# Attention: score stacks of 128 rows, zero rows on the query side, and the transposed maxima in the bank of the projections

**Profile.** One profiled execution on the slowest core, in us unless ns is written; L12 is line 12 of the kernel. 1 busy time (PEld: TensorE's weight loads), 2 busy tenths in 40 slices (PEclk: granted clock), 3 DMA queues, 4 the chain that ended last, 5 costly groups with the idle time before them and its releaser, 6 DMA issues. The chain is left out here.

```text
span 3473.3 us, 54977 instructions
## 1 busy us (share of the span) xinstructions
PE 2296.9 (66%) x14052; PEld 1530.2 (44%) x14053; DVE 2008.6 (58%) x5723; ACT 1127.6 (32%) x2153; POOL 1417.8 (41%) x1431
## 2 busy tenths in 40 slices
PE   3383888888888944840399997038884309999910
PEld 1271344444444413740288886013332308888810
DVE  7764777777776657565033366348996902335642
ACT  2121555555555531220144443001110204444400
POOL 0011211112211100102777777746662077777674
PEclk9695788788887677955699998559996559999955
DMA  3701222222222100010355564100001015565522
GB/s 92 259 0 22 63 61 60 57 55 57 64 56 57 44 11 1 0 76 17 94 166 167 159 168 131 51 19 0 0 0 76 0 53 163 167 169 157 162 63 82
DMA packets 335841, 269.07 MB, mean 77 GB/s; under 512 B 42188, under 2 KB 309394, under 8 KB 335250
## 3 DMA queue, kind: packets, MB, share of 16 engines
q1 hardware_dynamic: 201618, 150.67, 15.4%
q0 software_dynamic: 32768, 67.17, 6.4%
q10 hardware_dynamic: 101376, 50.34, 6.0%
HBM read 141.22 MB, written 125.83 MB: 77 GB/s over the span
## 5 line engine op out<-in xcount | busy, mean ns | idle before, releaser
L1134 DVE TENSOR_REDUCE att_maxima<-all_psum 128x2 f32<-128x512 f32 x512 | 350.1, 685 | 223.0 <-PE all_psum L791 206.7
L1517 POOL DMA_INDIRECT slots_x<-moe_b_x_scaled,moe_b_pos x256 | 250.2, 977 | 229.4 <-POOLq L1236 151.7
L1517 POOL DMA_INDIRECT slots_x<-moe_a_x_scaled,moe_a_pos x256 | 250.5, 979 | 217.2 <-POOLq L1236 139.5
L921 ACT ACTIVATE att_exps<-all_psum 128x512 f32<-128x512 f32 x512 | 291.5, 586 | 114.8 <-PE all_psum L779 112.3
L1528 POOL DMA_INDIRECT moe_b_gathered<-slots_y,moe_b_pos x256 | 247.3, 966 | 87.4 <-issue 78.9
L1528 POOL DMA_INDIRECT moe_a_gathered<-slots_y,moe_a_pos x256 | 247.1, 965 | 87.4 <-issue 79.0
L1685 DVE TENSOR_SCALAR moe_a_lin<-all_psum 128x512 f32<-128x512 f32 x96 | 66.4, 691 | 328.1 <-ACT moe_a_act_glu L1638 327.7
L1685 DVE TENSOR_SCALAR moe_b_lin<-all_psum 128x512 f32<-128x512 f32 x96 | 66.4, 691 | 327.8 <-ACT moe_b_act_glu L1638 327.4
L779 PE MATMUL all_psum<-att_q_stack,att_k_stack 75*128 75x256 bf16 x1024 | 227.3, 316 | 39.8 <-DMA att_q_stack<-att_maxima_parts 36.9
L791 PE MATMUL all_psum<-att_k_stack,att_q_stack 72*128 72x256 bf16 x1024 | 236.0, 319 | 22.1 <-DMA att_q_stack<-att_parts 11.4
L803 PE MATMUL all_psum<-att_exps,att_v_and_one 128*32 128x256 f32 x2048 | 190.5, 449 | 19.6 <-ACT att_attended_T L932 19.2
(11 more groups left out here) (498 smaller groups left out, 5347.7 us busy)
## 6 DMA issues: line engine op xcount, KB each, us to landing
slots_x<-zeros SPq DMA_DIRECT2D x48, 512.0 KB, 7.0
moe_a_slot_x<-slots_x SPq DMA_DIRECT2D x96, 256.0 KB
slots_y<-moe_a_slot_y ACTq DMA_DIRECT2D x96, 256.0 KB
moe_b_slot_x<-slots_x SPq DMA_DIRECT2D x96, 256.0 KB
slots_y<-moe_b_slot_y ACTq DMA_DIRECT2D x96, 256.0 KB
att_k_stack<-att_parts SPq DMA_DIRECT2D x192, 96.0 KB
att_parts<-att_qk_parts SPq DMA_DIRECT2D x64, 192.0 KB
att_q_stack<-att_parts SPq DMA_DIRECT2D x128, 64.0 KB
```

The source lines that it names most:

```text
L921: act.activation(probs[:, c % RING, :], bank[B_ATT[c % 2]], ACT.Exp, scale=float(1.0 / np.sqrt(DH))).then_inc(exp_ready, 1)
L1134: dve.tensor_reduce(maxima[:, qt, CH * pair:CH * (pair + 1)], bank[B_MAX[c % 2]].rearrange("p (h k) -> p h k", h=CH), AXX, ALU.max).then_i ...
L1517: pool.indirect_dma_start(out=slots_x, out_offset=bass.IndirectOffsetOnAxis(ap=pos[:, t, k:k + 1], axis=0), in_=xs_all[:, t, :], in_offset ...
```

**Starting point.**

| | us |
|---|---|
| median of 3 runs (3506.76 to 3532.86) | 3530.0 |
| the profiled execution | 3475.11 |
| its span | 3473.3 |
| PE (TensorE) busy | 2296.9 (66%) |
| DVE (VectorE) busy | 2008.6 (58%) |
| ACT (ScalarE) busy | 1127.6 (32%) |
| POOL (GpSimd) busy | 1417.8 (41%) |

**Reference program.**

```python
# L0 attention: 32 batches, 256 tokens, 16 heads of 8
kv = _ln(x, kvn_w, kvn_b) @ kv_w + kv_b
q = (_ln(x, qn_w, qn_b) @ q_w + q_b)          # both to (b, 16, 256, 8)
q = _rotary(q, x, rh_w, rh_b); k = _rotary(k, x, rh_w, rh_b)
qn = _ln(q, ln_w, ln_b); kn = _ln(k, ln_w, ln_b)
scores = jnp.einsum('bhqd,bhkd->bhqk', qn, kn) / np.sqrt(8)
attn = jax.nn.softmax(scores, axis=-1)
a = jnp.einsum('bhqk,bhkd->bhqd', attn, v)
return a.transpose(0, 2, 1, 3).reshape(b, c, dims) @ out_w + out_b
```

**Patch.** Both stacks get 128 rows. On the query side the rows beyond the 72 are zero, and three of them take the maxima later, through one more DMA a half stack; the key side has ones there. The maxima matmul contracts all 128 rows, as the attending one does. The transposed maxima go to bank 1, and the order of chunks and waits around the shared banks moves.

```diff
-        stack_q = [sb(f"q_stack{u}", [KR, H * SEQ], BF16) for u in range(2)]
-        stack_k = [sb(f"k_stack{u}", [KR, H * SEQ], BF16) for u in range(2)]
+        stack_q = [sb(f"q_stack{u}", [P, H * SEQ], BF16) for u in range(2)]
+        stack_k = [sb(f"k_stack{u}", [P, H * SEQ], BF16) for u in range(2)]
...
-        W_LOADS, STACK_DMAS = 18, 3 + 5
+        W_LOADS, STACK_DMAS = 18, 3 + 5 + 1
...
+                sp.dma_start(stack_q[v][NINE * DH:KR, cols].rearrange("r (a n) -> r a n", n=4 * D),
+                             core.zeros[0:PARTS, :, :].bitcast(BF16).rearrange("r a d -> r (a d)").unsqueeze(1)
+                             .broadcast_to([PARTS, HH * SEQ // (4 * D), 4 * D])).then_inc(stacked[v][half], 16)
...
 # TensorE: maxima_chunk
-                                     stack_q[u][0:rows, h * SEQ + qt * P:h * SEQ + (qt + 1) * P],
-                                     stack_k[u][0:rows, h * SEQ:(h + 1) * SEQ], start=True, stop=True)
+                                     stack_q[u][:, h * SEQ + qt * P:h * SEQ + (qt + 1) * P],
+                                     stack_k[u][:, h * SEQ:(h + 1) * SEQ], start=True, stop=True)
...
 # x_to_T
-                wait(pe, mrest_ready, min(2 * (b - 3) + 2, 2 * NB) if isinstance(b, int) else 2 * (b - 3) + 2)
+                wait(pe, attT_ready, b - 4)
...
 # project, t == 0
+                    wait(pe, mrest_ready, 2 * (b - 3) + 2)
                     wait(pe, x_ready, b - 4)
...
 # attended_to_T
-                wait(pe, mrest_ready, min(2 * b + 5, 2 * NB) if isinstance(b, int) else 2 * b + 5)
+                wait(pe, xT_ready, min(b + 5, NB) if isinstance(b, int) else b + 5)
...
 # output
-                wait(pe, proj_ready, BT * (min(b + 4, NB) if isinstance(b, int) else b + 4))
+                wait(pe, mrest_ready, min(2 * b + 5, 2 * NB) if isinstance(b, int) else 2 * b + 5)
...
 # maxima_to_T
                 if half == 0:
-                    wait(pe, mrest_ready, 2 * b)
-                    wait(pe, xT_ready, min(b + 3, NB) if isinstance(b, int) else b + 3)
+                    wait(pe, proj_ready, BT * (min(b + 3, NB) if isinstance(b, int) else b + 3))
                 else:
-                    wait(pe, xT_ready, min(b + 3, NB) if isinstance(b, int) else b + 3)
-                    wait(pe, attT_ready, b - 1)
+                    wait(pe, x_ready, b - 1)
                 for t in range(BT):
-                    last = pe.transpose(bank[B_X][0:HH, t * P:(t + 1) * P], maxima[:, t, half * HH:(half + 1) * HH],
+                    last = pe.transpose(bank[B_PROJ][0:HH, t * P:(t + 1) * P], maxima[:, t, half * HH:(half + 1) * HH],
...
 # TensorE: chunk of each piece of a step
-                    if attend and c == 1:
+                    if project_ and c == 1:
+                        x_to_T(i + 3)
+                    if attend and c == 2:
                         maxima_to_T(i, 1)
-                    if project_ and c == 3:
-                        x_to_T(i + 3)
...
-                    if maxima_ and c == 10:
+                    if maxima_ and c == 9:
                         maxima_to_T(i + 1, 0)
-                    if finish and c == 12:
+                    if finish and c == 11:
                         attended_to_T(i - 1)
-                    if finish and c == 14:
+                    if finish and c == 13:
                         output(i - 1)
```

More of the change, by code:

```diff
@@ L787, in maxima_chunk @@
                 wait(pe, max_ready, NC * (i + 1) + c - 1)
-                rows = NINE * DH
                 for n in range(CH):
@@ L937, in negated1 @@
                 wait(act, max_moved[1 - v][half], of_parity(b - 1, 1 - v, PARTS))
-                act.activation(mpart[:, half, 0, :], bank[B_X][0:HH, 0:SEQ], ACT.Copy, scale=-1.0
+                act.activation(mpart[:, half, 0, :], bank[B_PROJ][0:HH, 0:SEQ], ACT.Copy, scale=-1.0
                                ).then_inc(mpart1_ready, 1)
@@ L948, in step @@
                         exps(i, u, c)
-                    if attend and c == 1:
-                        negated1(i, u, 1)
-                    if project_ and c == 3:
+                    if project_ and c == 1:
                         wait(act, xT_psum, i + 4)
                         act.activation(xT[:, :], bank[B_X][:, 0:BT * P], ACT.Copy).then_inc(xT_ready, 1)
+                    if attend and c == 2:
+                        negated1(i, u, 1)
                     if prepare and c == 3:
@@ L972, in step @@
                                        ).then_inc(part2_ready, 1)
+                    if attend and c == 9:
+                        attended(i, 0)
+                    if maxima_ and c == 9:
+                        negated1(i + 1, 1 - u, 0)
                     if maxima_ and c == 10:
[L974 to L977, removed]
                         negated2(i + 1, 0)
-                    if finish and c == 12:
+                    if finish and c == 11:
                         wait(act, attT_psum, i)
@@ L1027, in _ @@
                 dve.memset(stack_k[u][64:, :], 1.0)
+                dve.memset(stack_q[u][64:, :], 0.0)
                 dve.memset(v1[:, u, :, :, :], 0.0)
@@ L1076, in rotate @@
             def rotate(b, u):
-                wait(dve, proj_ready, BT * (b + 1))
                 wait(dve, rope_ready, b)
@@ L1087, in radius_term @@
             def radius_term(b, u):
+                wait(dve, proj_ready, BT * (b + 1))
                 prep.count = b * PREP_LINKS
@@ L1141, in negated1 @@
                 wait(dve, mpart3_ready, 2 * b + half)
-                dve.scalar_tensor_tensor(mrest[:, :], bank[B_X][0:HH, 0:SEQ], -1.0, mpart[:, half, 0, :], ALU.mult,
+                dve.scalar_tensor_tensor(mrest[:, :], bank[B_PROJ][0:HH, 0:SEQ], -1.0, mpart[:, half, 0, :], ALU.mult,
                                          ALU.subtract).then_inc(mrest_ready, 1)
@@ L1155, in step @@
                         normalise(i + 2)
-                    if attend and c == 1:
+                    if prepare and c == 1:
+                        scale_heads(i + 2)
+                    if attend and c == 2:
                         negated1(i, 1)
-                    if prepare and c == 2:
-                        scale_heads(i + 2)
-                    if attend and c == 3:
+                    if scale_ and c == 3:
+                        scale(i + 4)
+                    if attend and c == 4:
                         negated2(i, 1)
-                    if scale_ and c == 4:
-                        scale(i + 4)
                     if finish and c in (6, 9):
                         divide(i - 1, c // 3 - 2)
+                    if project_ and c == 7:
+                        radius_term(i + 3, 1 - u)
                     if project_ and c == 8:
                         rotate(i + 3, 1 - u)
-                    if project_ and c == 10:
-                        radius_term(i + 3, 1 - u)
-                    if maxima_ and c == 10:
+                    if maxima_ and c == 9:
                         negated1(i + 1, 0)
@@ L1173, in step @@
                         head_totals(i + 3)
+                    if maxima_ and c == 11:
+                        negated2(i + 1, 0)
                     if project_ and c == 12:
                         centre(i + 3)
-                    if maxima_ and c == 12:
-                        negated2(i + 1, 0)
                     if project_ and c == 14:
```

**After the run.** Run time went down by 3.4%.

The changed kernel takes 3384.77 us (median of 10 runs, 3378.61 to 3387.29) against 3509.48 us for the kernel before, measured beside it (10 runs, 3473.41 to 3532.86): ratio 0.9662, 95% interval 0.9633 to 0.9691. The profiled executions are 3475.11 us before and 3374.26 us after. The runs before spread over 59 us, those after over 9.

What follows compares the result with a forecast made beforehand. The prediction took TensorE, slowed by its low clock in attention, as the bound, with VectorE next. From 3530 us it took 100 for the clock and 15 for waits: 3415 us, between 3365 and 3505.

Steps and rivals of the forecast that it cites:

- TensorE sets the pace and its clock is the cost: Attention stage: TensorE busy 747 of 880 us, mean clock 0.79, about 370 us of it at the lower level.
- Busy time does not explain the low clock; the rows given to a matmul do: Attention: clock 0.50 though TensorE is fully busy for 2 us; matmuls on 72 or 75 rows count as less activity than 128.
- The extra rows cost nothing: Score matmuls: a matmul still streams 256 columns, so 128 rows add no column cost.
- 90 to 110 us from the clock: Attention: expected gain from full stacks holding the clock up, out of at most 148 us if all low stretches went.
- the order's 15 us: Attention: gain counted for the new order from 75 us of maxima waits in 32 batches, most hidden or passed to VectorE.
- VectorE limits a step at 22 to 23 us: Attention: VectorE, with 631 us of work and links between engines, becomes the next limit, some 22 to 23 us a batch.
- 15 us from waits that leave TensorE: End of a batch: earlier maxima and the new order take shared-bank waits off TensorE, counted as 15 us.
- 3490 us should the clock not move: Whole kernel: if the clock does not move, only the waits count and the time is near 3490 us.
- The rival forecast of a slower kernel: Attention: clock stays, later second-half maxima and one shared bank add 1 us wait a batch, 3562 us; slower by over 1%: 0.07.

**Why the prediction came out as it did.**

The main cause of the measured gain is TensorE's granted clock in the attention. It rises from 0.81 to 0.98 from 500 to 1100 us of the span, because score matmuls contract 128 rows and no longer 72 and 75; a batch then takes 24.5 us where it took 27.6, and over 31 batches that makes 95.8 of the 100.8 us between the profiled spans. The edit that shows it changes nothing but the rows: in the new order, 72 and 75 rows gave 3517.55 us at a clock of 0.67 and 128 rows gave 3384.77 us at 0.98. With the 128 rows alone, in the old order, the kernel took 3417.71 us against 3488.44, at a clock of 0.92. With the new order alone, on 72 and 75 rows, it was 1.0% slower than the kernel before (0.7% to 1.4%).

Step by step:

- *TensorE sets the pace and its clock is the cost: right.* The kernel before spent its steps at 0.76 and 0.87 in turn, and the longer step is the one with the lower clock (28.2 and 26.4 us). In the longest execution of the new order on 72 and 75 rows, steps that stayed at 1.2 GHz had no idle time on TensorE at all.
- *Busy time does not explain the low clock; the rows given to a matmul do: right, now shown.* The evidence offered for it was thin: a high busy share beside a low clock (93% at 0.60) is in part the low clock's own doing, since it draws matmuls out, and the stage it was compared with (80% at 0.90) runs f32 matmuls of other shapes. The runs decide it. 96 rows gave 0.90 and 3421.32 us, between the 0.67 of 72 and 75 rows and the 0.98 of 128 in the same order. With rows 96 to 127 zero in both operands the time was 3381.13 us and the clock 0.99, so what these rows hold does not matter. With the new order on 72 and 75 rows one whole step of 32.69 us had TensorE busy from end to end at 1.2 GHz; the changed kernel runs a whole step at 2.4 GHz with 18.87 us busy of 23.98. The Trainium skill (TensorE: Matmul & The Clock Gate, section "What's actually happening") ties the clock to how busy TensorE has recently been, and its section on HAM oscillation to waits. By busy time alone these two steps come out the wrong way round, and the waits do not explain the gain either: from 500 to 1100 us TensorE's longest was 1.3 us before and 1.6 us after, and it idled 4.2 us a batch before and 5.3 after. Here the measurement decides: in one order, the number of contraction rows set the mean clock.
- *The extra rows cost nothing: right.* The shortest score matmul of 256 columns takes 269 or 270 ns on 72 and 75 rows and 269 to 272 ns on 128. It shows a median of 273 ns on 96 and on 128 rows, and its weight load 98 ns on both. This agrees with the Trainium skill (TensorE: Matmul & The Clock Gate, section "LDWEIGHTS"), which has the load's time go by columns and not by contracted rows.
- *90 to 110 us from the clock, all given to the rows, and the order's 15 us added to it: total about right, split wrong.* Rows alone brought 71 us (3488.44 to 3417.71), and the new order another 37 us on top of them (3417.71 to the 3381.13 of the changed kernel with rows 96 to 127 zero on the key side too, which behaves like the changed one). Only about 10 us of that is the order's own: steps at the full clock take 24.0 to 24.5 us in the new order and 24.3 to 24.9 in the old. The rest goes with fewer low spells, 0.98 for 0.92. Nor do the terms add up as the forecast had them: rows alone take off 71 us, the order alone adds 29, and both together take off 107 (3488.44 to 3381.13). That two misses of opposite sign gave nearly the right total is luck.
- *VectorE limits a step at 22 to 23 us: too low.* Steps wholly at the higher clock take 24.0 to 24.5 us. VectorE's 20 us of work and TensorE's 19 each wait for the other at the chunks (VectorE waits 87.9 us for the maxima matmuls in 24.5 steps, 3.6 us each).
- *15 us from waits that leave TensorE, and 3490 us should the clock not move: this step failed.* The 3490 was not worked out either: it takes 40 us off 3530 where the sum takes 15. The waits did not leave: TensorE idled 4.2 us a batch before, 5.3 with the changed kernel and 5.4 with the rows alone. The attended values' transposes gave up 24.5 us of waiting for the maxima's rest and got 19.3 us of waiting for the attended values; the transposes of q and k waited 14.4 us before and 35.8 after (all in 600 us). Without the rows the new order made the kernel 29 us slower, not 15 to 40 us faster, and its clock was lower. The rival forecast of a slower kernel supposed a steady clock and an extra 1 us of waiting a batch; it was the clock that moved.

The total of 3415 us was 30 us above the measured 3384.77: 20 us of it lie in the starting figure and 10 in the gain (115 us forecast, 124.7 measured). The 3530 us came from three runs, and the kernel before had a median of 3509.48 us over ten and 3488.44 us beside the experiments. Its spread (3465 to 3533) goes with its clock: beside the experiments, its shortest two executions (3465 and 3466 us) had 0.793 and 0.794 over the whole span and its longest (3511 us) 0.775. The changed kernel, mostly at one level in the attention, stays within 9 us.

What stays open: why the new order lowers the clock on 72 and 75 rows (over the whole span, 0.775 to 0.794 before and 0.761 to 0.770 with it) and raises it on 128 (0.823 or 0.824, and 0.832 to 0.836). The moves of x's transposes, of the maxima and of the banks were not tried one by one, nor was the small store of zeros taken out, which every changed version carries. Nor was it tried whether full rows in one of the two score matmuls would do, or whether rows count one by one or by filled groups of 32.

**What to carry to other kernels.**

Where TensorE sets the pace and shows a mean clock well under 1 while it is busy most of the time (85% here), look at how many contraction rows its matmuls are given: rows that add zero to the sums cost no columns, and here took 1.8% off by themselves and 3.4% with the new order (2.9% beside the same executions of the kernel before, with rows 96 to 127 zero on both sides). Judge a reordering only together with the clock: the same reordering was worth -37 us on full rows and +29 us on partly filled ones. Read a pipeline by its step at a given clock (24.0 to 24.5 us here), which tells what the order can give apart from what the clock gives.

**What the runs showed of the hardware.**

The clock follows the contraction rows that matmuls are given: in one and the same order, from 500 to 1100 us, 72 and 75 rows gave 0.67, 96 gave 0.90 and 128 gave 0.98. It is not the started groups of 32 that count, as 72, 75 and 96 rows all start three; rows one by one and filled groups both fit. Few rows do not forbid the higher level: the kernel before, on 72 and 75 rows, had one step at 2.4 GHz from end to end, early in the stage. In this line and the windows below stand the stretch, its length, busy us (instructions) of TensorE, its weight loads, VectorE, ScalarE and GpSimd, the granted clock, the DMA share and GB/s:

```profile
415.93:439.82 23.89, 19.06 (x160) 10.02 (x160) 20.58 (x53) 14.84 (x32) 5.31 (x7) 1.00 0.26 69
```

The low level can also last under full load. Here is TensorE with the new order on 72 and 75 rows, inside the step that stayed at 1.2 GHz (timeline: start, us, instruction, count):

```profile
543.65 0.64 PE L783 MATMUL all_psum<-att_q_stack,att_k_stack 75*128 75x256 bf16 x2
544.07 0.63 PE L794 MATMUL all_psum<-att_k_stack,att_q_stack 72*128 72x256 bf16 x2
544.50 1.49 PE L826 MATMUL all_psum<-att_w_in,att_x_norm_T 128*128 128x385 f32 x2
545.92 0.50 PE L827 MATMUL all_psum<-att_bias_rows,att_ones 3*128 3x385 bf16 x1
```

No line has idle time before it, and over the step's 32.69 us the granted clock never rose. In the changed kernel the clock fell after TensorE had waited, as these windows of 1 us show (708 to 714 us):

```profile
708.00:709.00 1.00, 0.56 (x8) 0.08 (x8) 0.81 (x3) 0.09 (x1) 0.00 (x0) 1.00 0.01 1
709.00:710.00 1.00, 0.00 (x0) 0.00 (x0) 1.00 (x3) 0.00 (x0) 0.00 (x0) 1.00 0.00 0
710.00:711.00 1.00, 0.95 (x7) 0.83 (x8) 0.83 (x2) 0.26 (x1) 0.00 (x0) 0.80 0.00 0
711.00:712.00 1.00, 1.00 (x5) 0.60 (x3) 0.43 (x1) 1.00 (x3) 0.00 (x0) 0.50 0.00 0
...
713.00:714.00 1.00, 1.00 (x5) 0.43 (x4) 0.00 (x0) 0.71 (x2) 0.00 (x0) 0.50 0.00 0
```

There the wait is that of the transposes of q and k for VectorE's scaled heads, 1.49 us, and the same wait stands in a step that stays at 2.4 GHz from end to end (757.38 to 781.36 us, granted clock 1.00):

```profile
710.05 0.66 PE L835 MATMUL all_psum<-ident,att_qk_normed 128*128 128x128 f32 x4 [1.49 <-DVE att_qk_normed L1128]
...
763.02 0.66 PE L835 MATMUL all_psum<-ident,att_qk_normed 128*128 128x128 f32 x4 [1.49 <-DVE att_qk_normed L1128]
```

It comes 24 times in the 600 us, and six steps hold a low spell. So this wait alone does not bring the clock down; what decides in which step it falls is not shown. The wait grew with both parts of the change (14.4 us in the 600 us before, 24.6 with the rows alone, 35.8 with the new order too). With full rows the clock came back within the step. Whether a shorter wait would keep it up was not tried; it is what to try next.
